# Weight rounding in pairs with a |q| grid, and a channel mix with receptance first

## The diff under test

Rounding: two chunks share one set of scale instructions, held in four stages instead of three. The bit mask is gone: ScalarE forms |q| times 2^22 + 1, VectorE takes its maximum with 2^22 + 1, and GpSimd adds and subtracts that grid as before. VectorE takes the scale product of eight chunks, where it had five. Channel mix: VectorE mixes `xr` first, TensorE forms the receptance ahead of the product with `fwk`, ScalarE squares the hidden values twice (once into the float32r tile, once in place), VectorE keeps the subtractions alone, and the last product waits for the low parts only where it reads them.

```diff
@@ -395,6 +395,8 @@
                 if t >= 1:
                     residual(t - 1)
                 other(2)
+            if beside:
+                beside.finish(dve)
...
@@ -412,6 +414,8 @@
             for t in range(NT):
                 if t + 1 < NT:
                     exponentials(t + 1)
+                if beside and t >= 1:
+                    beside.scalar(act, 2)
...
                                s.PS[:, 4:6, 0:groups * SQ].rearrange("p b (g q) -> p b g q", q=SQ)).then_inc(o_out, 1)
+                if beside:
+                    beside.scalar(act, 2)
+            if beside:
+                beside.scalar(act, 2)
 
...
-    BY_POOL = CHUNKS - 5
+    BY_POOL = CHUNKS // 2
+    STAGES = 4
+    GRID = 2.0 ** 22 + 1.0
...
     def chunk(self, n):
...
+    def scale_of(self, n):
+        return self.scale[n // 2 % len(self.scale)][:, n % 2]
+
+    def wait_joined(self, eng, n):
+
+        if n < self.BY_POOL:
+            eng.wait_ge(self.done, n + 1)
+        else:
+            eng.wait_ge(self.joined_dve, n - self.BY_POOL + 1)
+
     def vector(self, dve, ch, count):
 
-        for n in range(self.started, min(self.started + count, self.CHUNKS)):
+        v = self.nc.vector
+        for n in range(self.started, min(self.started + count, self.CHUNKS), 2):
             if n % (self.CHUNKS // 2) == 0:
                 dve.wait_ge(self.s.loaded["wg" if n == 0 else "wu"], 16)
-            self.fp4.divide(dve, ch, n, self.chunk(n))
-            self.started = n + 1
-
-            for k in range(self.CHUNKS):
-                if k >= self.BY_POOL and (k + 2 == n or (n == self.CHUNKS - 1 and k + 2 > n)):
-                    self.fp4.join(dve, self.nc.vector, k, self.chunk(k))
+            if n >= 2 * len(self.scale):
+                for k in range(2):
+                    self.wait_joined(dve, n + k - 2 * len(self.scale))
+            for k in range(2):
+                ch.add(v.tensor_reduce(self.scale_of(n + k), self.chunk(n + k), AX.X, ALU.max, apply_absolute_value=True))
+            ch.sync()
+            sc, inv = self.scale[n // 2 % len(self.scale)][:], self.inverse[:]
+            ch.link(v.tensor_scalar(sc, sc, float(np.float32(1 / 6)), 1e-12, ALU.mult, ALU.max))
+            ch.link(v.reciprocal(inv, sc))
+            ch.link(v.tensor_scalar(inv, inv, 1.0 - 2.0 ** -23, None, ALU.mult))
+            self.floor(dve, n)
+            self.join_by_vector(dve, n - 2)
+            for k in range(2):
+                if n + k >= self.STAGES:
+                    self.wait_joined(dve, n + k - self.STAGES)
+                v.tensor_tensor(blocks(self.q[(n + k) % self.STAGES][:]), self.chunk(n + k),
+                                inv[:, k].unsqueeze(2).broadcast_to([P, self.WIDTH // BLOCK, BLOCK]), ALU.mult).then_inc(self.divided, 1)
+            self.started = n + 2
+
+    def floor(self, dve, end):
+
+        for n in range(self.floored, end):
+            grid = self.grid[n % self.STAGES][:]
+            dve.wait_ge(self.sized, n + 1)
+            self.nc.vector.tensor_scalar(grid, grid, self.GRID, None, ALU.max).then_inc(self.ready, 1)
+        self.floored = max(self.floored, end)
+
+    def join_by_vector(self, dve, end):
+
+        for n in range(self.joined, end):
+            dve.wait_ge(self.rounded, 2 * n + 2)
+            self.join(self.nc.vector, n).then_inc(self.joined_dve, 1)
+        self.joined = max(self.joined, end)
+
+    def finish(self, dve):
+
+        self.floor(dve, self.CHUNKS)
+        self.join_by_vector(dve, self.CHUNKS)
+
+    def scalar(self, act, count):
+
+        for n in range(self.measured, min(self.measured + count, self.CHUNKS)):
+            act.wait_ge(self.divided, n + 1)
+            self.nc.scalar.activation(self.grid[n % self.STAGES][:], self.q[n % self.STAGES][:], ACT.Abs,
+                                      scale=self.GRID).then_inc(self.sized, 1)
+            self.measured = n + 1
+
+    def join(self, ops, n):
+
+        return ops.tensor_tensor(self.chunk(n), blocks(self.q[n % self.STAGES][:]),
+                                 self.scale_of(n).unsqueeze(2).broadcast_to([P, self.WIDTH // BLOCK, BLOCK]), ALU.mult)
 
     def pool(self, pool):
+
         for n in range(self.CHUNKS):
-            self.fp4.round(pool, n, self.WIDTH)
+            q, grid = self.q[n % self.STAGES][:], self.grid[n % self.STAGES][:]
+            pool.wait_ge(self.ready, n + 1)
+            self.nc.gpsimd.tensor_tensor(q, q, grid, ALU.add).then_inc(self.rounded, 1)
+            pool.wait_ge(self.rounded, 2 * n + 1)
+            self.nc.gpsimd.tensor_tensor(q, q, grid, ALU.subtract).then_inc(self.rounded, 1)
             if n < self.BY_POOL:
-                self.fp4.join(pool, self.nc.gpsimd, n, self.chunk(n))
+                pool.wait_ge(self.rounded, 2 * n + 2)
+                self.join(self.nc.gpsimd, n).then_inc(self.done, 1)
...
@@ -1712,6 +1792,11 @@
         @block.tensor
         def _(pe):
             tr.tensor(pe, nm)
+            pe.wait_ge(s.loaded["fwr"], 16)
+            pe.wait_ge(S["mixed"], KC)
+            pe.wait_ge(tr.ready, KC)
+            for t in range(NT):
+                linear_to_tokens(nc, bank(t), flat(xr[:]), t, s.fwr, 0, D).then_inc(S["r_ps"], 1)
             pe.wait_ge(S["x_lo"], KC)
             for g in range(HC):
                 pe.wait_ge(S["k_lo"], g + 1)
@@ -1723,16 +1808,13 @@
                         last = nc.tensor.matmul(bank(4 + g % 4), w[:, g, c, :], flat(x)[:, c], start=(k == 0), stop=(k == 3 * KC - 1))
                         k += 1
                 last.then_inc(S["h_ps"], 1)
-            pe.wait_ge(s.loaded["fwr"], 16)
-            pe.wait_ge(S["mixed"], 2 * KC)
-            pe.wait_ge(tr.ready, KC)
-            for t in range(NT):
-                linear_to_tokens(nc, bank(t), flat(xr[:]), t, s.fwr, 0, D).then_inc(S["r_ps"], 1)
             pe.wait_ge(S["v_split"], 2 * HC)
-            pe.wait_ge(S["h_lo"], HC)
+            pe.wait_ge(S["h_hi"], HC)
             for t in range(NT):
                 k = 0
                 for x, w in ((hidden_hi, fwv_hi[:]), (hidden_hi, fwv_lo[:]), (hidden_lo, fwv_hi[:])):
+                    if k == 2 * HC:
+                        pe.wait_ge(S["h_lo"], HC)
                     for g in range(HC):
                         last = nc.tensor.matmul(bank(4 + t), x[:, g, t * P:(t + 1) * P], w[:, g, :], start=(k == 0), stop=(k == 3 * HC - 1))
                         k += 1
@@ -1746,26 +1828,34 @@
             def key_weights(g):
                 nc.scalar.copy(fwk_hi[:, g], fwk[:, g]).then_inc(S["k_hi"], 1)
 
-            def round_hidden(g):
-                act.wait_ge(S["squared"], g + 1)
-                nc.scalar.copy(hidden_hi[:, g], hidden[:, g]).then_inc(S["h_hi"], 1)
+            def squared_high(g):
+                act.wait_ge(S["relu"], g + 1)
+                nc.scalar.activation(hidden_hi[:, g], hidden[:, g], ACT.Square).then_inc(S["h_hi"], 1)
+
+            def square(g):
+                act.wait_ge(S["h_hi"], g + 1)
+                nc.scalar.activation(hidden[:, g], hidden[:, g], ACT.Square).then_inc(S["squared"], 1)
 
             for g in range(AHEAD):
                 key_weights(g)
             for c in range(KC):
-                act.wait_ge(S["mixed"], c + 1)
+                act.wait_ge(S["mixed"], KC + c + 1)
                 nc.scalar.copy(xk_hi[:, c], xk[:, c]).then_inc(S["x_hi"], 1)
+            for t in range(NT):
+                act.wait_ge(S["r_ps"], t + 1)
+                nc.scalar.activation(gate[:, t, :], bank(t), ACT.Sigmoid).then_inc(S["gate_in"], 1)
             for g in range(HC):
                 if g + AHEAD < HC:
                     key_weights(g + AHEAD)
                 act.wait_ge(S["h_ps"], g + 1)
                 nc.scalar.activation(hidden[:, g], bank(4 + g % 4), ACT.Relu).then_inc(S["relu"], 1)
                 if g >= 1:
-                    round_hidden(g - 1)
-            round_hidden(HC - 1)
-            for t in range(NT):
-                act.wait_ge(S["r_ps"], t + 1)
-                nc.scalar.activation(gate[:, t, :], bank(t), ACT.Sigmoid).then_inc(S["gate_in"], 1)
+                    squared_high(g - 1)
+                if g >= 2:
+                    square(g - 2)
+            squared_high(HC - 1)
+            square(HC - 2)
+            square(HC - 1)
 
         @block.vector
         def _(dve):
@@ -1777,25 +1867,24 @@
                 v.tensor_tensor(fwk_lo[:, g], fwk[:, g], fwk_hi[:, g].bitcast(F32), ALU.subtract).then_inc(S["k_lo"], 1)
 
             def rest_of_hidden(g):
-                dve.wait_ge(S["h_hi"], g + 1)
+                dve.wait_ge(S["squared"], g + 1)
                 v.tensor_tensor(hidden_lo[:, g], hidden[:, g], hidden_hi[:, g].bitcast(F32), ALU.subtract).then_inc(S["h_lo"], 1)
 
             dve.wait_ge(tr.turned, KC)
+            tr.vector(dve, xa, diff, ((vec("cm_r"), xr),), S["mixed"])
             tr.vector(dve, xa, diff, ((vec("cm_k"), xk),), S["mixed"])
             for g in range(AHEAD):
```

(24 more changed lines are left out.)

## The program it belongs to

```python
_GRID = [0.0, 0.5, 1.0, 1.5, 2.0, 3.0, 4.0, 6.0]
_MID = [0.25, 0.75, 1.25, 1.75, 2.5, 3.5, 5.0]

def fp4_quant_dequant(x):                     # blocks of 16 along the last dim
    scale = jnp.max(jnp.abs(xb), axis=-1, keepdims=True) / 6.0
    scale = jnp.maximum(scale, jnp.float32(1e-12))
    xn = xb / scale
    idx = jnp.searchsorted(_MID, jnp.abs(xn))
    return (_GRID[idx] * jnp.sign(xn) * scale).reshape(shape)
# applied to w_gate and w_up (1408 x 512 each), and elsewhere to w_down, x and h
...
kk = jnp.square(jax.nn.relu(jnp.einsum('btc,hc->bth', xk2, ffn_Wk)))     # 2048 hidden
kv = jnp.einsum('bth,ch->btc', kk, ffn_Wv)
rkv = jax.nn.sigmoid(jnp.einsum('btc,oc->bto', xr2, ffn_Wr)) * kv
return x + rkv
```

## Where the time went without the edit

| what | us |
|---|---|
| median of 3 runs | 1672.26 (1671.02 to 1672.91) |
| the profiled execution, and its span | 1670.92, span 1669.1 |
| busy over the span: PE / DVE / POOL / ACT | 1452.6 / 775.1 / 558.5 / 466.5 |
| self attention with rounding, 208 to about 346: first score matmul, last rounding product | 208.19, 339.41 |
| busy from 279 to 330 (51 us): DVE / POOL / PE / ACT | 49.18 / 34.83 / 29.35 / 5.00 |
| busy from 1518 to 1557 (39 us): DVE / POOL / PE / ACT | 39.00 / 37.98 / 33.01 / 13.17 |
| GpSimd on the 16 chunks: add / subtract / scale product | 28.5 / 29.9 / 20.4 |
| VectorE, one chunk of 704: reduce / quotient / bits / maximum | 0.88 / 0.89 / 0.53 / 0.53 at the shortest |
| ScalarE, one 128 x 512 rounding or relu | 0.62 / 0.59 |
| receptance matmuls, 32 / product with fwv, per token tile of 48 | 13.90 / 11.0 |

### One profiled run, no edit

The page is one execution under the profiler, slowest core; times in us unless marked ns, Lnnn a source line. Parts: engine busy times, 40 slices in busy tenths (PEclk is TensorE's granted clock), DMA queues, the critical chain, the costliest instruction groups (busy, mean ns, idle before and its releaser), DMA issues. The chain is left out here.

```text
span 1669.1 us, 26535 instructions
## 1 busy us (share of the span) xinstructions
PE 1452.6 (87%) x11120; PEld 1061.9 (64%) x11120; DVE 775.1 (46%) x1333; ACT 466.5 (28%) x772; POOL 558.5 (33%) x315
## 2 busy tenths in 40 slices
PE   7778976567998999999999999999998896836796
PEld 3556765233544778888788888888886673315573
DVE  2454279989525342332323323222332316978913
ACT  0323201031112214243243433324243431303302
POOL 6101057656324043132122223132143224617701
PEclk9778965788998999999999999999999997967997
DMA  5300030010101411011011111111012116003000
GB/s 236 151 1 1 0 139 1 0 70 0 76 0 57 151 56 57 30 53 54 31 53 52 45 43 47 42 45 57 31 61 62 44 38 255 0 0 120 1 0 26
DMA packets 50101, 91.29 MB, mean 55 GB/s; under 512 B 28600, under 2 KB 41664, under 8 KB 46912
## 3 DMA queue, kind: packets, MB, share of 16 engines
q1 hardware_dynamic: 49984, 89.60, 15.2%
HBM read 79.89 MB, written 9.70 MB: 54 GB/s over the span
## 5 line engine op out<-in xcount | busy, mean ns | idle before, releaser
L1082 POOL TENSOR_TENSOR ctx_hi<-ctx_raw,one 128x1536 fp32r<-128x1536 f32 (+1 forms) x36 | 103.0, 2860 | 598.7 <-DMA ctx_raw<-in_ctx 369.6
L1367 DVE TENSOR_SCALAR_CACHE_REDUCE E<-PS 128x384 f32<-128x384 f32 (+1 forms) x256 | 131.8, 571 | 177.1 <-PE PS L1155 176.6
L1264 ACT COPY ET<-PS 128x512 f32<-128x512 f32 (+1 forms) x224 | 129.8, 586 | 292.5 <-PE PS L1178 223.5
L1336 DVE TENSOR_TENSOR V<-PS,vbias 128x512 f32<-128x512 f32 (+1 forms) x104 | 71.8, 691 | 218.4 <-PE PS L1122 218.3
L1178 PE MATMUL PS<-ident,E 128*128 128x128 f32 (+1 forms) x832 | 124.7, 275 | 8.9 <-ACT ET L1264 8.8
L1085 POOL TENSOR_TENSOR ctx_raw_r<-ctx_raw,ctx_hi 128x1536 fp32r<-128x1536 f32 (+1 forms) x36 | 131.3, 3647 | 2.8
L1122 PE MATMUL PS<-wv_lo,ctx_hi 128*128 128x512 f32 (+1 forms) x416 | 128.0, 408 | 0.0
L1122 PE MATMUL PS<-ctx_raw_r,wk_hi 128*128 128x384 f32 (+1 forms) x512 | 127.3, 354 | 0.0
L1122 PE MATMUL PS<-ctx_hi,wk_hi 128*128 128x384 f32 (+1 forms) x512 | 120.7, 357 | 2.3 <-POOL ctx_raw_r L1085 2.3
L1271 ACT ACTIVATE E<-E,peak 128x1601 f32<-128x1601 f32 x64 | 103.5, 1623 | 68.1 <-DVE peak L1372 68.1
L1122 PE MATMUL PS<-wv_hi,ctx_hi 128*128 128x512 f32 (+1 forms) x416 | 120.6, 412 | 0.8 <-issue 0.8
(11 more groups left out here) (283 smaller groups left out, 2417.1 us busy)
## 6 DMA issues: line engine op xcount, KB each, us to landing
ctx_raw<-in_ctx SPq DMA_DIRECT2D x27, 768.0 KB, 4.5
ctx_raw<-in_ctx_first SPq DMA_DIRECT2D x9, 900.0 KB, 4.6
rel_scr<-rel_out SPq DMA_DIRECT2D x8, 640.0 KB, 3.7
fwk<-in_fwk SPq DMA_DIRECT2D x1, 4096.0 KB, 25.5
fwv<-in_fwv SPq DMA_DIRECT2D x1, 4096.0 KB, 12.5
corr<-rel_scr SPq DMA_DIRECT2D x64, 48.0 KB
p_scr<-E SPq DMA_DIRECT2D x16, 192.0 KB, 2.3
near<-p_scr SPq DMA_DIRECT2D x64, 48.0 KB
```

The source lines that it names most:

```text
L1082: nc.gpsimd.tensor_tensor(ctx_hi[r][:, :, 0:n], ctx_raw[r][:, :, 0:n], one[:].unsqueeze(1).broadcast_to([P, KC, n]), ALU.mult).then_inc(S[ ...
L1264: nc.scalar.copy(ET[0:n, j % ET_RING, :], src[0:n, :]).then_inc(S["et_out"], 1)
L1336: v.tensor_tensor(V[0:rows, at % V_RING, :], bank(4 + NUMBER[unit] % 2)[0:rows, :], vbias[0:rows, :], ALU.add).then_inc(S["v_out"], 1)
L1367: v.tensor_scalar(E[:, p, k0:k0 + n], bank(r)[:, 0:n], 1.0, None, ALU.mult, ALU.max, accum_out=tops[:, p, c:c + 1]).then_inc(S["s_out"], 1)
```

## A guess before measuring

The prediction took both places as bounded by VectorE, with GpSimd beside it. It summed 19 us from the rounding and 16 from the channel mix to 35 off 1672, giving 1637 us, range 1626 to 1653.

## On the chip

Change in run time: -1.6%.

The changed kernel takes 1645.94 us, median of 4 (1644.17 to 1647.27), against 1672.51 us for the kernel before, median of 4 beside it; the ratio is 0.9842 with an interval of 0.9825 to 0.9859. It is 26.6 us faster. The predicted time was 1637 with a range of 1626 to 1653.

The account below looks back on a forecast made before the run.

Parts of the forecast that it names:

- two terms: Channel mix: last product starts near 1575 instead of 1592.2, 16 us; self attention's rounding: last product near 320, not 339.4, 19 us.
- The low clock at the start: Channel mix: a little off the 17 us gained there, for a low clock at the start.
- VectorE loses two masks and one set of scale instructions: Self attention, per pair of chunks: masks save some 16 us over 16 chunks, halved small instructions about 8 to 10 more.
- It gains three products of 0.9: Self attention: VectorE takes over three scale products at 0.9 us each, which cost GpSimd 1.85 each.
- GpSimd has about 70 us of work: Self attention: GpSimd loses three products of 1.85 us, then has about 70 us of work, which starts later.
- The way to the other side: Self attention: longer loop with in-order waits costs 25 us, eats the channel mix's gain: 1680 us; chance of slower 0.02.

## Looking back

### Why the prediction was right or wrong

The time came out 26.6 us lower, inside the range, and 9 us above the forecast of 1637. The larger part of the gain is the channel mix: alone it gave 14.7 us, and the new rounding alone 9.2. The forecast's two terms were 16 and 19 us; the first held and the second did not.

The channel mix was right in mechanism and near in size. The forecast was that TensorE's waits were the whole matter there: 9.4 us before the first product and 1.5 to 2 in most later groups. With `xr` mixed first, the receptance was to fill the first, and with the squares on ScalarE VectorE was to keep pace. It put the start of the last product 70.2 us after the layer's start (1575 against 1504.8); it started after 70.7, from 87.35. The whole layer with the KAN layer behind it gained 17.8 us, and with this half of the change alone the kernel went from 1670.73 to 1656.06 us. The low clock at the start, forecast as a small loss, is there: the 32 receptance matmuls took 15.8 us at a granted clock of 0.88, in place of 13.9 at 1.00. The waits were overstated, though: only the last seven of the 16 groups waited, 11.4 us in all, and some 4 us of the 16 that the groups lost came from a granted clock of 1.00 where it had been 0.95, which was no term of the forecast. Which of its two parts, the receptance first or the squares on ScalarE, gave how much was not measured.

The rounding was to give 19 us and gave 7.6; alone it took the kernel to 1661.54 us. Three steps carried that term.

- "VectorE loses two masks and one set of scale instructions" per pair of chunks. The masks were priced at their stretched 0.99 us, 16 us in all. Putting sixteen masks back into the changed kernel lengthened the self attention by 14.7 us. That is near the price, in part by luck: there they took 1.54 us each, and other instructions beside them waited 9.6 us less. The scale factors and corrections lost even more than the 8 to 10 us of the forecast: 27.1 us became 6.9.
- "It gains three products of 0.9", and the quotients kept their 0.89. This is the step that failed, and it is the main cause of the shortfall. The 16 quotients went from 14.2 to 34.1 us and the products from 5.8 (five) to 17.0 (eight). That is 31 us of the 37 that masks, scale instructions and reciprocals had saved. With GpSimd's instructions cut to 16 columns the same quotients and products took 0.90 us each, 13.8 and 6.8 us. So they are long because GpSimd works at the same time. In sum VectorE's own work fell by 11.3 us and its waiting for GpSimd rose from 30.5 to 37.7.
- "GpSimd has about 70 us of work" (78.8 less three products of 1.85 is 73): it was busy 78.9 us on the chunks, against 78.8 before, though it had three products fewer, because it waits for VectorE as well: its subtraction rose from a mean of 1.87 us to 2.18.

The forecast read the stretch as a property of the short one-input instructions, since in the self attention of the kernel before they carried most of it, and the quotient behind them never showed it. The same trace had signs of the opposite. VectorE's own scale products in this layer, with two inputs as well, took 1.18 us in the mean, where the shortest was 0.89. In the channel mix VectorE's two-input instructions of 512 columns took 1.5 to 1.8 us while GpSimd ran and 0.68 once GpSimd was through; the forecast used the 1.5 to 1.8 without asking what they would be alone. The quotient of the self attention came in the shadow of a 0.19 us instruction that had just waited a GpSimd instruction out. The change took half of those away, and put the maximum, which releases GpSimd, right ahead of the quotients. The Trainium skill, SBUF — State Buffer, section "Who interferes with whom", says that VectorE and GpSimd share one pair of ports, that a VectorE instruction with two SBUF inputs contends with GpSimd's reads, and that the order of issue decides which of them is blocked. The traces agree: the same quotient took 0.89 us and GpSimd's product 2.13 where they started together, and 2.36 in the mean of the eight quotients of the up weights in the changed kernel, with GpSimd under way. The section also says that a reduction never contends on this chip; here its 704 columns took 0.87 to 0.88 us in the mean, before and after, with GpSimd's full work and with its work cut to 16 columns.

Between the two changed layers and behind the first, the FP4 layer gained 1.9 us and the cross attention and time mix lost 3.7. Of the loss, 2.4 us lie in the cross attention's opening, which took 26.21 us at a granted clock of 0.83 against 23.85 at 0.94; an execution with the old rounding, and so the same code up to that point, took 26.29 us at 0.83, and 987.45 us for cross attention and time mix together, where the changed kernel took 987.22. So the loss belongs to the execution. The FP4 layer took 172.63 us in the changed kernel and 175.61 with the new rounding alone, the same code up to there, so its gain of 1.9 is within what executions differ by as well.

The way to the other side, a loop over ScalarE, VectorE and GpSimd that stalls, did not come: VectorE idled 2.1 us between 225.6 and 331.8, and 5.4 us in the same work before.

### What to carry to other kernels

Where GpSimd works beside VectorE, price each VectorE instruction by whether it meets GpSimd: here 704 columns with two SBUF inputs cost 0.9 us alone and 2.36 in the mean beside GpSimd instructions of 1.67 alone. A short length in the old trace may only say that something ahead of it had done the waiting. So look at the instruction in front before keeping that price, and look through the other layers of the same trace for the same kind of instruction with and without GpSimd: here the channel mix had both, 1.5 to 1.8 us and 0.68. A product whose operands are ready earlier is worth moving into TensorE's wait for another's, and squares onto a ScalarE with time to spare; the two together held their forecast.

### What was not expected of the hardware

Two 704-column two-input instructions in a row on VectorE do not pass together: they take turns with GpSimd, 4.64 us for two, while GpSimd's own instructions rise from 1.67 to about 2.2 us. An instruction of 44 columns takes the same kind of wait (0.81 and 0.88 us in the mean, 0.186 with GpSimd's instructions cut to 16 columns), and the quotient behind it passed in 0.89 us all 16 times; behind a maximum of 704 columns that had waited (2.00 us) it took 2.35. And more instructions meant more waiting, not only the same waiting shared out: 16 masks of 0.53 us added 14.7 us to the stage, 8.4 of their own and some 6.5 of waiting.
